# Selective scan with an fp8 layer on eight cores: four state buffers, three decay buffers, and a sum two states behind its scan

### What is the reference?

```python
x = L0_attn_u                                  # (32, 1024, 512)
xn = _layernorm(x, axis=-1)
x_dbl = xn @ W_x.T                             # 64 + 2 * 16 columns
delta_r, Bm, Cm = jnp.split(x_dbl, [64, 80], axis=-1)
delta = softplus(delta_r @ W_dt.T + b_dt)
A_bar = exp(delta[..., None] * -exp(log_A))    # 16 states for each of 512 channels
b_el = delta[..., None] * Bm[:, :, None, :] * xn[..., None]
h = scan along the length of  h[t] = A_bar[t] * h[t-1] + b_el[t]
y = einsum('bldn,bln->bld', h, Cm) + xn * D_param
ffn = fake_quant_fp8(xn) @ fake_quant_fp8(weight).T + bias   # one scale for the whole of xn
return x + y + ffn
```

### What does the change do?

`h` gets 4 buffers instead of 5, and `avals` gets 3 instead of 2, with the waits adjusted; the fourth buffer of squares in the first part moves from `h[:, 4]` to `avals[:, 2]`. `LAG` goes from 3 to 2: at the slots of state n TensorE adds up state n - 2. The last sums of a chunk so stand in slots 4 to 7 of the next, and `TAKE_AT`, the slots at which VectorE takes `Y`, goes from 9 to 12 to 5 to 8. A scan's wait for a free buffer of `h` names the sum of state n - 4, before n - 5.

```diff
--- before.py
+++ after.py
@@ -18,8 +18,9 @@
 NS = 16
 RANK = 64
 BC0 = RANK
-LAG = 3
-NH = 5
+LAG = 2
+NH = 4
+NA = 3
 NBP = 2
 NM = 2
 EPS = 1e-5
@@ -58,7 +59,7 @@
           "sum0": 21, "lost0": 23, "sum1": 25, "lost1": 27, "sum2": 29, "lost2": 31, "sum3": 33, "lost3": 35,
           "turn0": 48, "turn1": 51, "turn2": 54, "turn3": 57}
 
-TAKE_AT = [9, 10, 11, 12]
+TAKE_AT = [5, 6, 7, 8]
 
 POOL_AT = {7: ("add_delta", 0), 9: ("add_delta", 1),
            11: ("round_up", 0), 12: ("round_up", 1), 13: ("round_back", 0), 14: ("round_back", 1)}
@@ -174,7 +175,7 @@
 
 
         bT = sb("bT", [P, 2, NC, D])
-        avals = sb("avals", [P, 2, NC, L])
+        avals = sb("avals", [P, NA, NC, L])
         h = sb("h", [P, NH, NC, L])
         crep = sb("crep", [P, NCREP, L])
         state = sb("state", [P, NS, NC])
@@ -240,7 +241,7 @@
 
         def squares(b):
 
-            return (xnT[:, 1], delta[:, 1], h[:, 3], h[:, 4])[b % SQ_GROUPS]
+            return (xnT[:, 1], delta[:, 1], h[:, 3], avals[:, 2])[b % SQ_GROUPS]
 
 
         Y = [psum(f"Y{i}", [P, D]) for i in range(NC)]
@@ -544,7 +545,7 @@
 
             def decay(K, q, n, c):
 
-                a.activation(avals[:, n % 2, c], delta[:, q, c], ACT.Exp,
+                a.activation(avals[:, (K * NS + n) % NA, c], delta[:, q, c], ACT.Exp,
                              scale=Aneg[:, c, n:n + 1]).then_inc(a_ready, 1)
 
             a.preload_act_table_set("natural_log_exp_and_others")
@@ -633,7 +634,7 @@
                         unit = K * (NS * NC) + n * NC + c
                         if n == 0 and c == 0:
                             act.wait_ge(delta_ready, 2 * K + 2)
-                        wait(act, scan_done, unit - 2 * NC + 1)
+                        wait(act, scan_done, unit - NA * NC + 1)
 
                         if unit >= NC:
                             decay(K, q, n, c)
@@ -905,7 +906,7 @@
                         dve.wait_ge(a_ready, unit + 1)
                         dve.wait_ge(b_ready, unit + 1)
                         initial = 0.0 if q == 0 else state[:, n, c:c + 1]
-                        v.tensor_tensor_scan(h[:, (K * NS + n) % NH, c], avals[:, n % 2, c], BP[unit % NBP][:, :],
+                        v.tensor_tensor_scan(h[:, (K * NS + n) % NH, c], avals[:, (K * NS + n) % NA, c], BP[unit % NBP][:, :],
                                              initial, ALU.mult, ALU.add).then_inc(scan_done, 1)
                         if q == 0 and c == 2:
                             save_state(K, n, 0)
```

### What does the profiler show before the change?

How to read it: one execution, slowest core, us unless ns; L and a number is a source line. 1 busy time by engine, 2 the same in 40 slices (tenths; PEclk the granted TensorE clock), 3 DMA queues, 4 the chain that set the end, 5 groups by cost and what they waited for, 6 DMA issues and landing times.

```text
span 1074.5 us, 17485 instructions; the slowest of 8 cores (1062.3 to 1074.5 us)
## 1 busy us (share of the span) xinstructions
PE 861.6 (80%) x6202; PEld 718.0 (67%) x6218; DVE 957.7 (89%) x1107; ACT 940.5 (88%) x1795; POOL 715.6 (67%) x316
## 2 busy tenths in 40 slices
PE   3677977885378987888898788888887888898997
PEld 3666767785256766676776577676766676676776
DVE  2889889989798998899889989998998899899987
ACT  1689788888779997999999799999998999999984
POOL 0003000000278997799799969987997899799996
PEclk8898889888689999999999999999999999999999
DMA  8887788995012112211221131122112211211321
GB/s 247 270 279 231 246 300 285 301 313 197 2 32 87 40 42 87 81 40 51 80 79 50 53 113 44 40 89 81 40 49 81 80 40 51 80 50 40 95 54 59
DMA packets 41741, 120.26 MB, mean 112 GB/s; under 512 B 5075, under 2 KB 5075, under 8 KB 34486
## 3 DMA queue, kind: packets, MB, share of 16 engines
q1 hardware_dynamic: 41654, 119.13, 34.3%
HBM read 110.47 MB, written 8.65 MB: 111 GB/s over the span
## 4 chain that ended last, share of the span: by engine, by line
PE 32%; ACT 27%; DVE 19%; issue 10%; DMA 7%; POOL 3%; SPq 1%; DVEq 0%; POOLq 0%; ACTq 0%
PE BP L1120 12%; ACT bT L541 10%; ACT avals L547 9%; PE Y L1080 7%; DVE h L908 7%; DMA avals<-in_L_attn_u 4%; DVE bT L856 3%; PE Y L1049 3%; DMA h<-in_L_attn_u 3%; PE M L993 3%; POOL h L465 2%; PE Y L1098 2%; DVE xt L801 2%; DVE soft L766 2%; ACT xn L494 2%
## 5 line engine op out<-in xcount | busy, mean ns | idle before, releaser
L465 POOL TENSOR_TENSOR h<-h,crep 128x1024 f32<-128x1024 f32 x256 | 602.4, 2374 | 188.7 <-DVE state L808 152.7
L1120 PE MATMUL BP<-ident,bT 128*128 128x128 f32 x2048 | 327.8, 284 | 101.4 <-DVE h L908 49.5
L541 ACT ACTIVATE bT<-duT,BT 128x512 f32<-128x512 f32 x512 | 363.9, 712 | 38.0 <-PE BP L1120 37.6
L1120 PEld LDWEIGHTS BP<-ident,bT 128*128 128x128 f32 x2048 | 230.0, 142 | 200.0 <-DVE h L908 107.3
L547 ACT ACTIVATE avals<-delta,Aneg 128x512 f32<-128x512 f32 x512 | 363.4, 711 | 0.0
L908 DVE TENSOR_TENSOR_SCAN h<-avals,state,BP 128x512 f32<-128x512 f32 x256 | 314.4, 1266 | 29.4 <-PE BP L1120 14.3
L908 DVE TENSOR_TENSOR_SCAN h<-avals,BP 128x512 f32<-128x512 f32 x256 | 304.8, 1211 | 34.0 <-ACT avals L547 19.2
L1080 PE MATMUL Y<-ident,h 128*128 128x128 f32 x2048 | 308.0, 274 | 3.1 <-POOL h L465 3.1
L1080 PEld LDWEIGHTS Y<-ident,h 128*128 128x128 f32 x2048 | 241.3, 141 | 3.8 <-POOL h L465 3.8
L435 POOL TENSOR_TENSOR delta<-soft,work 128x1024 f32<-128x1024 f32 x16 | 37.8, 2361 | 75.1 <-DVE work L775 75.1
L1049 PE MATMUL Y<-ident,h 128*128 128x128 f32 x496 | 69.7, 298 | 17.9 <-DMA h<-in_L_attn_u 17.7
(11 more groups left out here) (148 smaller groups left out, 959.3 us busy)
## 6 DMA issues: line engine op xcount, KB each, us to landing
h<-in_L_attn_u SPq DMA_DIRECT2D x38, 1024.0 KB, 7.1
crep<-c_rows SPq DMA_DIRECT2D x128, 256.0 KB, 3.1
avals<-in_L_attn_u SPq DMA_DIRECT2D x26, 1024.0 KB, 6.8
xt<-in_L_attn_u SPq DMA_DIRECT2D x8, 1024.0 KB, 7.2
out<-xt SPq DMA_DIRECT2D x8, 1024.0 KB, 5.6
work<-in_L_ffn_weight SPq DMA_DIRECT2D x1, 1024.0 KB
c_rows<-dbl SPq DMA_DIRECT2D x8, 32.0 KB, 6.7
soft<-in_L_attn_W_x SPq DMA_DIRECT2D x1, 192.0 KB
```

Of the source, the lines that this page charges most:

```text
L465: g.tensor_tensor(hn, hn, crep[:, step % NCREP].unsqueeze(1).to_broadcast([P, NC // 2, L]), ALU.mult).then_inc(prod_done, 1)
L541: ins = a.activation(bT[:, s % 2, i], duT[:, q, i], ACT.Copy, scale=BT[:, q, i, n:n + 1])
L1120: last = t.transpose(BP[unit % NBP][:, j * P:(j + 1) * P], bT[:, buffer, j, c * P:(c + 1) * P], ident[:, :])
```

### What were the times without the change?

| what | value |
|---|---|
| time, median of 3 runs | 1074.9 us (1073.53 to 1077.6) |
| the profiled execution's own time | 1076.26 us |
| span of the profile (slowest of 8 cores) | 1074.5 us (cores 1062.3 to 1074.5) |
| busy: TensorE, VectorE, ScalarE | 861.6, 957.7, 940.5 us |
| busy: GpSimd | 715.6 us |
| busy VectorE, ScalarE, GpSimd from 270 us on (804 us) | 728.45, 731.04, 700.95 us |
| granted TensorE clock from 370 us on | 0.98 to 1.00 |
| GpSimd, products L465 | 256 of 2374 ns mean |

### What did the forecast say?

TensorE, VectorE and ScalarE run nearly in step, each over 80% busy, GpSimd off the path. Seven boundaries of 4 us (28 us), a little in the first chunk, under 1 us back at the end: 1074.9 + 29, about 1104 us, range 1085 to 1116.

### What happened to the run time?

Change in run time: +1.6%.

The changed kernel takes 1093.3 us (1092.38 to 1094.97, median of 4 runs) against 1076.25 us for the kernel before (1073.53 to 1078.67): the ratio is 1.0155, 95% interval 1.0125 to 1.0184, so it is about 17 us slower. That lies in the range, 11 us under the forecast of 1104 us.

A forecast was written before the change was run, and what follows sets the result against it.

The forecast's parts named there:

- The cause: At chunk boundaries, with a lag of two, TensorE's sums wait for GpSimd's products, late from six extra passes in states 7 to 14.
- The size of a boundary: Each chunk boundary loses about 5.3 us at most; 1 to 1.5 us is absorbed, leaving about 4 us.
- the 28 us of the sum: Over the whole kernel, seven chunk boundaries of 4 us each lose 28 us.
- little more in the first chunk: In the first chunk a little more is lost, as GpSimd has passes in states 0 to 3 too; no separate size.
- The end: The last chunk has no extra passes, so the end gains nearly nothing, under 1 us.
- little slack to catch up: VectorE, with four takes beside its scans, can hardly catch up; its scans waited 24.1 and 17.6 us in 590 us.
- The strongest way to the other side: ScalarE runs up to one state ahead during the stall, refilling VectorE's idle time: nothing lost, about 1073 us; chance of same 0.05.
- The third decay buffer: On ScalarE it removes no wait, because the double buffer of bT holds ScalarE sooner; no gain.
- the fourth buffer of `h`: With four h buffers the scans keep their slack, as sums come a state earlier; no cost.

### Why was the prediction right in direction and main cause, and too high by 11 us?

**The cause: confirmed.** The prediction said that sums two states behind their scans must wait at each chunk boundary for GpSimd's products, because six extra passes in states 7 to 14 put GpSimd behind. TensorE's idle time ahead of the sums rose from 3.1 to 45.5 us, each wait ending with a product. With GpSimd's four fp8 rounding passes cut to 4 of 512 columns in both kernels, the change cost 2.0 us (1065.62 against 1067.59 us) instead of 17; the two other extra passes stayed whole, so the four suffice. That is the main cause of the measured outcome: the lag of two exposes GpSimd's backlog, for 28 us over seven boundaries, of which 10 come back by another way, told below.

**The size of a boundary: the mean came out by luck.** The prediction read one boundary, the one into chunk 5, where the later of two products would come 5.3 us too late; it took off 1 to 1.5 us that would be absorbed, and put 4 us at all seven. The trace of the kernel before shows that they are not alike. Into chunk 4, for one, the products of state 15 end at 694.20 us, with the first two of five in the first row below (timeline from 684 to 700 us), and the place where they would be wanted, TensorE's sums of state 14, is at 691.00 us: 3.2 us too late.

```profile
689.54 11.65 POOL L465 TENSOR_TENSOR h<-h,crep 128x1024 f32<-128x1024 f32 x5
...
691.00 0.60 PE L1080 MATMUL Y<-ident,h 128*128 128x128 f32 x4
```

The same reading at the boundaries into chunks 1 to 7 gives 5.3, 3.3, 5.4, 3.2, 5.3, 3.3 and 6.7 us, 32.4 us together and not seven times 5.3. They cost 5.1, 2.5, 5.7, 2.8, 4.5, 3.1 and, with the stretch to the end, 4.5 us: 28.1 us against the 28 us of the sum. So about 0.6 us a boundary was absorbed, less than the 1 to 1.5 us put down for it, which no row showed, and the two errors cancelled.

**The first chunk and the end: small, one wrong.** The "little more in the first chunk" did not come: from the `step` pass that prepares the first chunk to that chunk's slot 48 the changed kernel took 78.80 us against 78.79 us. The end was put at under 1 us of gain, and from slot 14 of the last chunk on it took 74.5 us against 74.6 us.

**The step that failed: that the boundaries' loss reaches the end whole.** The prediction took VectorE to have little slack to catch up, and that held: in chunks 2, 4 and 6 only 0.1 us each came back. But it also held GpSimd's backlog in the kernel before to cost nothing, since the sums did not wait for it. It did cost something, on another engine: in chunks 1, 3 and 5 VectorE's `step` pass over the fp8 powers (the clamp and scaling of the fp8 rounding) took 3.74 to 3.79 us where it takes 0.7 us undisturbed, because it ended only after GpSimd's run of products; in chunk 5 TensorE then idled 3.49 us and ran the next four transposes in 1.12 us instead of 0.6, at a granted clock of 0.50 (1.2 GHz) for the first 2 us, and the scans that followed waited 1.54 us. With the change TensorE's waits had held VectorE back at the boundary, so GpSimd had caught up when the pass came: 1.97 us, 1.78 us of idle time on TensorE, clock 1.00 (2.4 GHz). That gave back 3.3 to 3.5 us in each of three chunks, 10 us. With the pass left out of both kernels the change cost 28.5 us (1060.88 against 1089.41 us), the sum as the prediction had it. The pass of 3.74 us stands in the trace of the kernel before, next to passes of 0.78 us in chunks 2, 4 and 6; the prediction had no term for it.

The Trainium skill, "SBUF — State Buffer", section "Who interferes with whom", says that a VectorE operation such as tensor_scalar in its two-port mode and a GpSimd operation exclude each other for a whole instruction, and that the one that issues first goes first. The trace agrees on the exclusion: where the pass met a product, it ended 0.55 to 0.56 us after one, in both kernels. On the order it agrees in some places and not in others, and there the measurement decides: the pass at 805.97 us stood behind the product then running and also behind the next, which began at 806.81 us and ended at 809.15 us, and so it was in chunks 1, 3 and 5; the pass at 511.10 us stood behind the running product alone, which ended at 511.33 us, and the next product, recorded from there, took 2.79 us in place of some 2.36. What decides between the two no run shows.

**The strongest way to the other side: did not happen.** It was that ScalarE runs ahead during the stall and its lead refills VectorE's idle time. ScalarE's waits for TensorE rose from 37.6 to 58.1 us from 280 us on: it ran into the double buffer of its scaled inputs `bT` and stood. The part that came back has the other cause above.

**The buffers: no part in the loss in the chunks.** The third decay buffer was said to remove no wait, and the fourth buffer of `h` to keep its slack: ScalarE's decays had 0.0 us of idle time ahead of them before and after, and no scan waited for a free buffer of `h`. With the lag and the takes changed alone the chunks took the same time as with the whole change (607.3 against 607.0 us for the six periods from slot 48 of the first chunk to slot 48 of the seventh). In all that kernel took 1100.1 us against 1093.3 us; the rest lies ahead of the chunks, where the cores of one execution differ by up to 15 us, and whether the moved buffer of squares has a part in that is not shown.

### What carries over to other kernels?

An engine with a mean load below the others may still be late in one stretch: before shortening the distance between a producer and its consumer, compare the end of each product with the start of its use at each such place, not at one of them and not over the whole span (5.3 us too late at one boundary, 3.2 us at the next). And a backlog that delays nobody by a semaphore can still delay another engine: if one instruction of fixed size takes 0.7 us in one place and 3.7 us in another, find what ran beside it, since a change that shifts the two against each other will give or take that difference. When a forecast cost comes out smaller than its parts, take out the suspected hidden gain from both kernels and measure the pair again.

### What did the runs show of the hardware?

A VectorE pass of 128x2048 bf16 that meets GpSimd products ended 0.55 to 0.56 us after a product, and it could be overtaken by a product that began 0.84 us after it: 3.74 us in all, where the undisturbed pass takes 0.67 us. Elsewhere it went ahead of the next product: 0.78 us, with that product 0.4 us longer. One such delay cost twice here: the 3.49 us that TensorE stood idle were followed by work at about half its rate (1.12 us instead of 0.66 us for four transposes, granted clock 0.50, the level of 1.2 GHz), which an idle time of 1.78 us was not (granted clock 1.00).
